# Attention and expert FFN in one kernel: the loads of phase 1 spread over its blocks, constants and copies put elsewhere

### What does this kernel compute?

```python
xn = layernorm(x)
# attention: 16 heads of width 16, causal
q, k, v = split(xn @ w_qkv)
attn = softmax(where(causal, q @ k.T / sqrt(256), -1e30))
a = (attn @ v) @ w_o
# FFN: a two-layer router, top 2 of 8, at most 1024 tokens an expert
logits = relu(xn @ rw1 + rb1) @ rw2 + rb2
vals, ids = top_k(logits, 2); probs = softmax(vals)
pos = running count of each expert's tokens; keep = pos < 1024
disp[ids, pos] += xn * keep
h = relu(disp @ ew1 + eb1); eo = h @ ew2 + eb2
y = sum over the 2 choices of eo[ids, pos] * probs * keep
out = x + a + y
```

### What was edited?

The x loads of phase 1 are no longer preceded by 26 other loads behind block 3: the stacks of ks and qs for the first two units, and w1 and v, are issued behind blocks 3, 4, 6, 7 and 8. GpSimd's constants (low part of w_o, zeros, ones in ks) come in two halves, behind block 1's normalization and behind block 0's last part. The low part of rw1 is computed in two halves; the bias rows have a semaphore of their own. TensorE runs 13 and 5 matmuls whose result nobody reads, ahead of block 0. In the last block the copies `rest(2)` and `rest(3)` stand inside the choice, and ScalarE's last copies and the exponential of the gap move into unit 0; TensorE enters phase 2 by the banks it needs. The transpose of the first maxima goes behind `qk_tile(0)`. In the first three FFN chunks the next chunk's T stands ahead of S0.

```diff
-        FIRST = [(c, k) for c in range(4) for k in ("H0", "H1", "H2", "H3", "S0", "T", "S1")]
+        LAYERS = ["H0", "H1", "H2", "H3"]
+        FIRST = [(c, k) for c in range(3) for k in LAYERS + ["T", "S0", "S1"]]
+        FIRST += [(3, k) for k in LAYERS + ["S0", "T", "S1"]]
...
-                    for g in range(2):
-                        load_stack(ks[g], 1, TERMS_K, 0, g, qk_ready[g])
-                        load_stack(qs[g], 0, TERMS_Q, 0, g, qk_ready[g])
-                    sp.wait_ge(rw1_lo, 1)
+                if n in (3, 7):
+                    load_stack(ks[n // 4], 1, TERMS_K, 0, n // 4, qk_ready[n // 4])
+                if n in (4, 8):
+                    load_stack(qs[n // 8], 0, TERMS_Q, 0, n // 8, qk_ready[n // 8])
+                if n == 6:
+                    sp.wait_ge(rw1_lo, 2)
                     load_w1(0)
                     load_v(0, 0, 0)
...
+            pool.wait_ge(ln_done, 3)
+            def constants(i):
+                if i == 0:
+                    pool.wait_ge(wo_hi, 1)
+                    nc.gpsimd.tensor_tensor(wol[:, :, :], wos[:, :, :], woh[:, :, :].bitcast(F32), ALU.subtract)
+                    nc.gpsimd.memset(wth[:, :].bitcast(F32), 0.0)
+                    nc.gpsimd.memset(wtl[:, :].bitcast(F32), 0.0)
+                for k in range(2):
+                    o = nc.gpsimd.memset(ks[2 * i + k][:, :, :, :].bitcast(F32), ONES2)
+                if i:
+                    o.then_inc(k_ones, 1)
+            constants(0)
...
                 for k in range(4):
                     third(n, k)
+                if n == 0:
+                    constants(1)
+                    pool.wait_ge(s_fill, 16 * E)
...
+            act.sem_inc(exp_done, 2)
...
+                    if n < NB - 1:
+                        gap_exp(n)
+                        second(n, 2)
+                        second(n, 3)
-            act.sem_inc(exp_done, 2)
...
                     exps(u, slot // HG, slot % HG)
+                    if u == 0 and slot in (0, 1):
+                        second(NB - 1, 2 + slot)
+                    if u == 0 and slot == 1:
+                        gap_exp(NB - 1)
...
+            def low_rw1(half):
+                q = slice(H // 2 * half, H // 2 * (half + 1))
+                nc.vector.tensor_tensor(rw1l[:, :, q], stage[:, :, q], rw1h[:, :, q].bitcast(F32), ALU.subtract
+                                        ).then_inc(rw1_lo, 1)
...
                         rest(n, 1)
+                        if n == NB - 1:
+                            rest(n, 2)
+                            rest(n, 3)
...
-            rest(NB - 1, 2)
-            rest(NB - 1, 3)
...
+            def keep_clock(times):
+                for _ in range(times):
+                    mm(bR[:, :], onesb[:, :], causal[:, :], start=True, stop=True)
             pe.wait_ge(c_pool, 2)
+            keep_clock(13)
             transposes(0, 0)
-            pe.wait_ge(s_load, 16 * 4)
+            pe.wait_ge(s_bias, 16 * 2)
             nc.tensor.transpose(bL[:, 0:9 * MH], brow[:, :], ident[0:9 * MH, 0:9 * MH]).then_inc(c_bias, 1)
+            keep_clock(5)
...
                     qk_tile(0)
+                    if n == NB - 2:
+                        pe.wait_ge(lo_done, 2 * n + 4)
+                        pe.wait_ge(s1_max, APART + 2 + early_chunks(n, 2)[1] + 1)
+                        nc.tensor.transpose(bAV[0][0:16, 0:P], mxA[0][:, :, :].rearrange("p j t -> p (j t)"), ident[:, :]
+                                            ).then_inc(mt_ready, 1)
...
+                if u == 0 and s == 0 and j < 2:
+                    done, v = g_value(NB - 1, 12 + j)
+                    pe.wait_ge(done, v)
...
-            pe.wait_ge(g_act, (NB + 2) * GA)
-            pe.wait_ge(g_dve, (NB + 2) * GD)
+            done, v = g_value(NB - 1, 11)
+            pe.wait_ge(done, v)
```

More of the change, by code:

```diff
@@ L173, in layer_kernel @@
         s_load = sem("small_loads")
+        s_bias = sem("bias_rows_loaded")
         s_rw1 = sem("rw1_loaded")
@@ L475, in _ @@
             sp.dma_start(stage[:, :, :], rw1.rearrange("(k p) n -> p k n", p=P)).then_inc(s_rw1, 16)
-            sp.dma_start(brow[0:8 * MH, :], eb1.rearrange("e (m p) -> (e m) p", p=P)).then_inc(s_load, 16)
-            sp.dma_start(brow[8 * MH:9 * MH, :], rb1.rearrange("(m p) -> m p", p=P)).then_inc(s_load, 16)
+            sp.dma_start(brow[0:8 * MH, :], eb1.rearrange("e (m p) -> (e m) p", p=P)).then_inc(s_bias, 16)
+            sp.dma_start(brow[8 * MH:9 * MH, :], rb1.rearrange("(m p) -> m p", p=P)).then_inc(s_bias, 16)
             sp.dma_start(rb2b[:, :], rb2.rearrange("(a e) -> a e", a=1).to_broadcast([P, E])).then_inc(s_load, 16)
@@ L872, in _, with second, gap_exp @@
             act.wait_ge(c_rest, 1)
+            def second(n, k):
+                s, v = g_value(n, 10 + k)
+                act.wait_ge(s, v)
+                nc.scalar.activation(qst[k][:, 1, :], res[k][:, :], ACT.Copy).then_inc(b2_done, 1)
+            def gap_exp(n):
+                act.wait_ge(gap_ready, n + 1)
+                nc.scalar.activation(one["egap"][:, :], one["gap"][:, :], ACT.Exp).then_inc(e_done, 1)
             for i in range(NB // PB):
@@ L895, in first @@
                                              ).then_inc(b1_done, 1)
[L897 to L901, removed]
                     first(0)
                     first(1)
-                    second(0)
-                    second(1)
+                    second(n, 0)
+                    second(n, 1)
                     first(2)
                     first(3)
[L909 to L912, removed]
-            act.sem_inc(exp_done, 2)
+                    if n < NB - 1:
+                        gap_exp(n)
+                        second(n, 2)
+                        second(n, 3)
             RS = 1.0 / float(C) ** 0.5
@@ L1067, in _ @@
             dve.wait_ge(rw1_hi, 1)
-            nc.vector.tensor_tensor(rw1l[:, :, :], stage[:, :, :], rw1h[:, :, :].bitcast(F32), ALU.subtract
-                                    ).then_inc(rw1_lo, 1)
+            def low_rw1(half):
+                q = slice(H // 2 * half, H // 2 * (half + 1))
+                nc.vector.tensor_tensor(rw1l[:, :, q], stage[:, :, q], rw1h[:, :, q].bitcast(F32), ALU.subtract
+                                        ).then_inc(rw1_lo, 1)
+            low_rw1(0)
             for k in range(KC):
                 low(k, 0, 0)
-            dve.wait_ge(s_load, 16 * 4)
             dve.wait_ge(c_bias, 1)
             nc.vector.tensor_copy(biasT[:, :], bL[:, 0:9 * MH]).then_inc(c_bias, 1)
+            low_rw1(1)
             statistics(1, 1, 1)
+            dve.wait_ge(s_load, 16 * 2)
             nc.vector.memset(vst[:, :, :, :], 1.0)
@@ L1293, in _ @@
                         reduce(u + 1, ahead(u, slot) // HG, ahead(u, slot) % HG, (u + 1) % 2, bS1)
-                    if u == 0 and slot == 1:
+                    if u == 0 and slot == 2:
                         weights(NB - 1)
@@ L1395, in _ @@
                         if m == 4:
+                            pe.wait_ge(rw1_lo, 2)
                             if n == NB - 1:
@@ L1427, in _ @@
                     pe.wait_ge(lt_done, n + 1)
+                    pe.wait_ge(s_load, 16 * 2)
                     for r in range(2):
@@ L1433, in _ @@
                     early(n, 2)
[L1434 to L1438, removed]
                     def qk_tile(k):
@@ L1603, in _ @@
                         s1_chunk(u + 1, ahead(u, slot) // HG, ahead(u, slot) % HG, g1, bS1)
-                    if u == 0 and slot == 0:
+                    if u == 0 and slot == 2:
                         places(NB - 1)
```

### Where does the old version spend its time?

How to read it: one execution, slowest core, us unless ns; L and a number is a source line. 1 busy time by engine, 2 the same in 40 slices (tenths; PEclk the granted TensorE clock), 3 DMA queues, 4 the chain that set the end, 5 groups by cost and what they waited for, 6 DMA issues and landing times.

```text
span 1792.9 us, 35718 instructions
## 1 busy us (share of the span) xinstructions
PE 1718.9 (96%) x12077; PEld 1097.6 (61%) x12077; DVE 1382.1 (77%) x4052; ACT 1158.1 (65%) x2425; POOL 824.3 (46%) x822
## 2 busy tenths in 40 slices
PE   6995999998899999999999999999999999999998
PEld 5774777775456566556655655565565556555655
DVE  6664787776678788888888888888888888888882
ACT  4552544444766777677677667776777777677666
POOL 5552555554533543453354334443543443444334
PEclk9997999998999999999999999999999999999999
DMA  9666655444344545454544545453556444454412
GB/s 326 220 165 192 191 172 157 153 150 126 81 89 74 101 81 106 70 104 87 89 93 75 102 72 91 84 103 72 101 81 110 73 100 96 78 93 75 79 37 51
DMA packets 159255, 197.29 MB, mean 110 GB/s; under 512 B 26699, under 2 KB 134227, under 8 KB 158944
## 3 DMA queue, kind: packets, MB, share of 16 engines
q1 hardware_dynamic: 135392, 173.68, 42.1%
q0 software_dynamic: 23680, 21.33, 7.8%
HBM read 113.32 MB, written 93.91 MB: 116 GB/s over the span
## 4 chain that ended last, share of the span: by engine, by line
PE 83%; DVE 6%; ACT 3%; issue 3%; DMA 3%; SPq 2%; POOL 1%; DVEq 0%; ACTq 0%; POOLq 0%
PE bank L1330 20%; PE bank L1466 15%; PE bank L1487 15%; PE bank L1364 13%; PE bank L1334 5%; PE bank L1335 5%; PE bank L1336 5%; DVE bank L1166 2%; DMA xb<-in_L_attn_x_dram 1%; PE bank L1430 1%; SPq L493 1%; DMA xd<-disp 1%; ACT pt L923 1%; PE bank L1451 1%; PE bank L1343 1%
## 5 line engine op out<-in xcount | busy, mean ns | idle before, releaser
L923 ACT ACTIVATE pt<-bank 128x512 f32<-128x512 f32 (+3 forms) x1536 | 747.1, 494 | 391.5 <-PE bank L1466 365.6
L1166 DVE CUSTOM_DVE_ANT_0 bank<-bank,causal 128x128 f32<-128x128 f32 (+3 forms) x1024 | 502.9, 498 | 190.6 <-PE bank L1364 175.0
L1466 PE MATMUL bank<-qs,ks 98*128 98x512 bf16 (+3 forms) x1536 | 519.2, 338 | 11.6 <-ACT pt L923 7.1
L1364 PE MATMUL bank<-ks,qs 96*128 96x512 bf16 (+3 forms) x1536 | 502.6, 330 | 14.7 <-DVE mxB L1169 6.4
L1169 DVE TENSOR_REDUCE mxB<-bank 128x1 f32<-128x512 f32 x512 | 347.9, 688 | 46.4 <-PE bank L1364 39.1
L1466 PEld LDWEIGHTS bank<-qs,ks 98*128 98x128 bf16 x1536 | 148.5, 97 | 307.7 <-ACT pt L923 215.5
L745 POOL TENSOR_SCALAR_AFFINE_SELECT pt<-pt 128x512 f32<-128x512 f32 x256 | 169.0, 660 | 359.3 <-ACT pt L923 358.3
L1487 PE MATMUL bank<-pt,vh 128*32 128x512 f32 (+3 forms) x3072 | 329.7, 501 | 0.6 <-POOL pt L745 0.6
L767 POOL TENSOR_TENSOR hl<-hf,hh 128x512 fp32r<-128x512 f32 x128 | 164.0, 1281 | 128.7 <-ACT hh L965 128.7
L1364 PEld LDWEIGHTS bank<-ks,qs 96*128 96x128 bf16 x1536 | 149.9, 99 | 51.7 <-DVE mxA L1166 13.4
L1330 PE MATMUL bank<-w2h,hl 128*128 128x256 f32 x512 | 178.1, 348 | 0.0
(11 more groups left out here) (172 smaller groups left out, 3164.7 us busy)
## 6 DMA issues: line engine op xcount, KB each, us to landing
qk_parts<-qst SPq DMA_DIRECT2D x64, 384.0 KB, 2.6
ks<-qk_parts SPq DMA_DIRECT2D x192, 128.0 KB, 4.4
qs<-qk_parts SPq DMA_DIRECT2D x192, 128.0 KB, 7.1
v_ones<-vst SPq DMA_DIRECT2D x64, 256.0 KB
wstage<-in_L_ffn_ew_dram SPq DMA_DIRECT2D x16, 1024.0 KB, 7.7
vh<-v_ones SPq DMA_DIRECT2D x32, 512.0 KB, 3.7
disp<-fill SPq DMA_DIRECT2D x8, 1088.0 KB, 11.8
xd<-disp SPq DMA_DIRECT2D x32, 272.0 KB, 8.3
```

Source lines behind the costliest of these rows:

```text
L923: nc.scalar.activation(pt[s % 2][:, j, 0:nq], bS2[j % 2][:, 0:nq], ACT.Exp, scale=RS).then_inc(exp_done, 1)
L1166: nc.vector.tensor_tensor_reduce(bank, bank, causal[:, 512 - nk:512], 1.0, LOWEST, ALU.add, ALU.max, accum_out=dst).then_inc(s1_max, 1)
L1364: o = mm(bank[:, 0:nk], qs[g][0:KR, qt // 4, j, P * (qt % 4):P * (qt % 4 + 1)], ks[g][0:KR, kc, j, 0:nk], start=True, stop=True)
L1466: o = mm(bank[:, 0:nq], ks[g][0:KR + MROWS, kt // 4, j, P * (kt % 4):P * (kt % 4 + 1)], qs[g][0:KR + MROWS, c, j, q0 - 512 * c:512], start ...
```

### How long did it take before?

| what | value |
|---|---|
| time, median of 3 (range) | 1790.37 us (1789.29 to 1792.35) |
| profiled execution, its own time | 1794.62 us |
| its span in the trace | 1792.9 us |
| TensorE busy over the span | 1718.9 us (96%) |
| VectorE, ScalarE, GpSimd busy | 1382.1, 1158.1, 824.3 us |
| TensorE busy in 20 to 40 us, granted clock | 16.66 of 20 us, 0.91 |
| TensorE busy in 133 to 155 us, granted clock | 0.02 of 22 us, 0.58 |
| granted clock in 155 to 157 us | 0.50 |
| one 512-column pass of phase 1 on the chain, at 157.91 and at 84.54 us | 0.43 and 0.23 us |
| TensorE busy in 424 to 444 us, granted clock | 14.53 of 20 us, 0.82 |
| start of the logit sums (L1451) in blocks 0 to 3 | 38.59, 62.15, 85.70, 109.25 us |
| the same in block 4 | 154.98 us |

### What was expected?

The prediction took TensorE, busy for 96% of the span, to bound the kernel; its terms 20 + 1.5 + 5 + 2.5 + 2 = 31 us gave 1760 us, range 1752 to 1769.

### Did it help?

New time over old: 0.9869, so faster.

| | kernel before | changed kernel |
|---|---|---|
| median | 1790.75 us (1789.29 to 1792.35) | 1767.14 us (1764.7 to 1770.45) |
| ratio | | 0.9869, 95% interval 0.9851 to 0.9888 |
| profiled execution, its own time | 1794.62 us | 1767.57 us |
| its span | 1792.9 us | 1765.9 us |
| TensorE busy | 1718.9 us (96%) | 1718.7 us (97%) |

The kernel became 23.6 us faster (1790.75 - 1767.14). TensorE's work is the same; what went is time in which it waited. The two spans lie 27.0 us apart, more than the medians: the profiled execution of before took 3.9 us longer than that kernel's median, so the traces tell where time went, and the medians how much.

The account below looks back on a forecast made before the run.

Parts of the forecast that it names:

- the loads: Phase 1, block 4: 26 loads in the sync queue delay the next x tile; spreading them gives 20 us back.
- the constants: Block 0: Pool's memsets of ks slow VectorE's normalization for block 1; issuing them later gives 5 us back.
- the restart at half clock: Phase 1, after block 4's wait: matmuls take 0.43 instead of 0.23 us for some 3 us; 1.5 us back.
- The clock-keeping matmuls: Start of the kernel: save about 1.5 us but may push the transposes back by as much; counted as nothing.
- the entry to phase 2: End of phase 1: rest ahead of the second choice shortens TensorE's 3.2 us wait by 2.5 us.
- The last term: End of phase 1: the moved transpose of the maxima and T first bring 2 us.
- The way to the other side: Five blocks with added loads: x late by 5 us, clock dropped for 2 more; 35 us against 31, 1795 us.
- One reading of the prediction: Whole kernel: TensorE's standstill or lower clock, where alone the change can win, lies almost all in phase 1.

### Why was the prediction right and where its sum was off?

The forecast of 1760 us, 31 us faster, with 1752 to 1769 as its range, had the direction and the two main causes right, the loads and the constants; 1767.14 us lies near the range's upper end, and the sum was 7 us too large.

**The main cause is the loads.** The prediction said that 26 loads in one row in the sync queue held back the next x tile, that VectorE's statistics and with them the logit copy waited for it, and that spreading the loads would give back 21.5 us (20 of the wait and 1.5 of the restart at half clock). Spreading them alone in the kernel before gave 21.3 us (1793.44 to 1772.19 us), and the wait for the logit copy fell from 22.2 to 0.3 us in its trace. That the terms fit so closely is in part luck. In the traces of before and after, the changed kernel's lead, read at each block's logit copy, grows by 22.5 us from block 3 to block 4 and by 2.0 us more up to block 7; then blocks 8 to 10, behind the last two groups of six loads, give 2.9 us back: 21.6 us. The forecast kept 0 to 3 us of stall for block 4, where TensorE's wait is only 0.2 us; the loss came four blocks later. Two details differ. The load issued at 132.71 us, which the prediction took for that of x, was that of v; the x load went out at 133.31 us. And the delay is not place in the queue alone: with one x load put ahead of the unbroken burst the kernel gained 16.1 us, and TensorE waited 7.0 us one block later, because the stores behind the burst took 14.31 us to issue and the next x load stood behind them. The Trainium skill, "DMA: Bandwidth & Descriptors", section "Queues, rings and completion order", says that each transfer engine takes a ring's descriptors in order. The trace fits that, with 18.87 us for an x tile behind the burst against a median of 5.2 us over the five x loads from 60 to 200 us, that tile among them.

**The constants were sized right.** Forecast 5 us, because VectorE's normalization for block 1 took 9.85 us beside Pool's constants, against 1.42 us for block 0's. The lead at block 3 is 4.9 us, and with the constants back in front the changed kernel is 5.6 us slower. One normalization was held 8.89 us, until the last of seven Pool instructions was over. The Trainium skill, "SBUF — State Buffer", section "Who interferes with whom", has VectorE, in its modes that use two ports, and GpSimd lock each other out of a shared pair of ports for a whole instruction, and names tensor_scalar among the operations that can take it. The trace agrees that VectorE stood fully blocked, but for a whole row of Pool instructions: the first of the seven, the low part of w_o, took only 1.28 us. The clock-keeping matmuls were put at nothing; without the moved constants they brought nothing (block 3's logit copy at 108.49 us against 107.74 us), as TensorE then waits for the same late normalization (block 1's transposes at 29.63 against 29.68 us). What they bring with the constants moved was not tried. The new place of the constants also costs a little: in the four traces that have it, the lead over the kernel before falls from 5.9 to 6.2 us at block 0 to 4.9 to 5.3 us at block 2, and with the constants in front it does not move. What takes this 1 us was not followed up.

**The step that failed is the entry to phase 2**, where the last block's copies now stand inside its choice of experts. It was put at 2.5 us on the ground that TensorE's wait for the last copies would shrink. It shrank, from 3.2 to 0.9 us, and TensorE entered phase 2 30.2 us earlier than before (405.66 against 435.88 us); but VectorE's first score maximum there came only 27.1 us earlier (409.53 against 436.67 us), and TensorE then waited 3.1 us for it. With this one part of the change undone the kernel took 1767.55 us against 1767.63 us. In the traces the new entry even costs a little: from the last logit copy to the end of the span the four kernels with the old entry took 1367.0, 1366.5, 1366.7 and 1367.0 us, the four with the new one 1367.9, 1368.7, 1367.5 and 1369.1 us. The gain is lost in waits for VectorE. The first fence has its first score maximum in the kernel before and TensorE's wait for these maxima in the 40 us behind the last logit copy, the second its timeline in the changed kernel and the same wait:

```profile
436.67 0.70 DVE L1166 CUSTOM_DVE_ANT_0 bank<-bank,causal 128x512 f32<-128x512 f32 x1 [0.98 <-PE bank L1364]
...
PE bank L1364 <- DVE mxA L1166: 1.2, 2, 1.0
```

```profile
404.72 1.49 DVE L1128 TENSOR_TENSOR res<-bank,qst 128x512 f32<-128x512 f32 x2 [1.18 <-ACT qst L921]
...
407.46 1.06 DVE L1150 TENSOR_TENSOR m<-oh 128x32 bf16<-128x32 f32 x1
408.45 1.16 DVE L1152 TENSOR_TENSOR gap<-top 128x4 f32<-128x4 f32 x1
409.53 0.69 DVE L1200 CUSTOM_DVE_ANT_0 bank<-bank,causal 128x512 f32<-128x512 f32 x1
...
PE bank L1396 <- DVE mxA L1200: 4.8, 2, 3.1
```

Before, VectorE waited 0.98 us for TensorE at that point; now it comes to it without waiting, straight from its own earlier work, and TensorE waits. The two copies now stand inside the choice with 1.18 us of waiting for ScalarE, and two operations that took 0.19 and 0.15 us in the kernel before take over 1 us here, while GpSimd runs two subtractions from 407.33 to 409.59 us. Counted from the last logit copy, VectorE gets to its first maximum after 11.5 us (409.53 - 398.01) instead of 10.8 us. In a second trace of the changed kernel the last of these operations took 0.15 us and the maximum came after 10.5 us, yet the stretch to the end was 1368.7 us. So the traces show that VectorE sets this step; why the whole stretch is 0.5 to 2.6 us longer stays open.

**The last term, 2 us for the moved transpose and T first,** was 1.3 us: the moved transpose shortened the time from block 14's logit copy to block 15's from 25.05 to 23.73 us. In the kernel before, TensorE waited there for the maxima that it transposes, a wait that is gone from the changed kernel:

```profile
PE bank L1437 <- DVE mxA L1166: 1.4, 1, 1.4
```

T first shows no gain: with it, but the old entry, the stretch from the last logit copy to the end is 1367.0 us, as in the kernel before (1792.9 - 425.86).

So the trace pair reads 4.9 + 21.6 + 1.3 - 0.9 = 27 us (the last term is what was lost behind the last logit copy) where 31 was forecast. The other 3.4 us (27.0 - 23.6) are the spread between executions: the profiled execution of before took 1794.62 us, 3.9 us over its median. In a later run the changed kernel was 25.6 us faster (1793.26 to 1767.63 us). Part of that spread can be seen: of two traces of the changed kernel, 3.9 us apart (1765.9 and 1769.8 us), block 9's logit copies already stand 3.1 us apart (251.28 and 254.40 us). In the slower one the granted clock was 0.50 (1.2 GHz, the lower of its two levels) from 228 to 234 us, in block 8, where the faster one had 1.00; in both, TensorE had stood still behind a late x tile, busy for 0.57 and 0.77 of the 2 us from 224 to 226 us.

The way to the other side, late x tiles in all five blocks with added loads at 7 us each, did not come: the five late tiles held VectorE for 6.8 us in all. The drop of the clock that it named was seen behind one of them, in the slower of those two traces.

One reading of the prediction does not hold for the whole kernel: it put almost all of TensorE's standstill in phase 1. Of the 74.0 us in which TensorE was not busy before (1792.9 - 1718.9), 42.4 us lie in the first 440 us.

### What carries over to other kernels?

In a queue that issues in program order, place a load by when its data is needed, and spread a burst over several stages: putting the urgent tile first saved 16 us, and the burst still cost 7 us one block later. Before counting a shorter wait as gain, follow which engine sets the next step; 2.4 us less waiting of TensorE were worth nothing where VectorE set the pace. Keep setup work of GpSimd away from a VectorE operation that a block waits for.

### What was not expected of the hardware?

- One 128x256 normalization on VectorE stayed blocked for 8.89 us behind seven GpSimd instructions in a row, most of it four memsets of 7.05 us together; it did not get in between them.
- Issuing is not always a fixed cost: with one x load put ahead of the unbroken burst, six ks loads took 2.93 us to issue, but four v stores behind the burst 14.31 us, the longest of them 6.60 us against a median of 0.67 us for such a store from 40 to 200 us. What held them is not shown.
